# Graph attention sums: key one-hots of a quad by one comparison, a ring of nine gathered pairs

### Which function is being tuned?

```python
def _gat_conv(h_in, src, dst, eattr, W, a_src, a_dst, We, a_e, b, n_nodes):
    h = h_in @ W
    alpha_src = h @ a_src
    alpha_dst = h @ a_dst
    alpha_e = eattr @ We @ a_e
    alpha = alpha_src[src] + alpha_dst[dst] + alpha_e
    alpha = jax.nn.leaky_relu(alpha, NEG_SLOPE)
    m = jax.ops.segment_max(alpha, dst, num_segments=n_nodes)
    ea = jnp.exp(alpha - m[dst])
    denom = jax.ops.segment_sum(ea, dst, num_segments=n_nodes)
    coef = ea / denom[dst]
    out = jax.ops.segment_sum(h[src] * coef[:, None], dst, num_segments=n_nodes)
    return out + b
...
skip = x
h = _gat_conv(x, src, dst, eattr, W1, as1, ad1, We1, ae1, b1, n)
h = jax.nn.relu(h)
h = _gat_conv(h, src, dst, eattr, W2, as2, ad2, We2, ae2, b2, n)
h = jax.nn.relu(h)
h = _gat_conv(h, src, dst, eattr, W3, as3, ad3, We3, ae3, b3, n)
return h + skip
```

### Which lines change?

- One `tensor_tensor` on VectorE compares a quad's four keys, each repeated eight times, with a table of the 200 key values that is laid out as 25 x 4 x 8; the one-hots of the four chunks lie interleaved in blocks of eight. It compared each chunk's key with the 200 values by a `tensor_scalar`.
- ScalarE repeats the keys, in its loop ahead of the table's copy.
- TensorE reads each chunk's one-hots as 25 runs of eight elements, 32 elements apart.
- The ring has nine slots; three lie in the place of `xT`, which is stored to DRAM at the attention's setup and read back in the third layer into the place of `hi_hot`.
- The two subtractions that split the rows into parts are made by VectorE, the first ahead of the first one-hot of the pick phase and the second behind it. GpSimd waits for its scatters at the end of the gathers and no more ahead of them.

```diff
-SLOTS = 6
+SLOTS = 9
+OWN_SLOTS = 6
...
+    iota_quad = sb("iota_quad", [P, NT, 4, WIN], BF16)
+    hi_flat = sb("hi_hot", [P, CH * NT], U8)
+    hi_hot = hi_flat[:].rearrange("p (c h) -> p c h", h=NT)
+    x_last = hi_flat[:].bitcast(F32)[:, 0:NP]
...
             def _(sp):
+                sp.dma_start(d_xT, xT[:]).then_inc(x_kept, 16)
...
+                nc.vector.tensor_copy(iota_quad[:], iota_key[:].rearrange("p (h w) -> p h w", w=WIN)[:, :, None, :]
+                                      .to_broadcast([P, NT, 4, WIN]))
...
-            ring = kb("sum_ring", [P, SLOTS, 4 * GATHERED, ROW], BF16)
+            own_ring = kb("sum_ring", [P, OWN_SLOTS, 4 * GATHERED, ROW], BF16)
+            x_ring = xT[:].bitcast(BF16)[:, 0:(SLOTS - OWN_SLOTS) * 4 * GATHERED * ROW].rearrange(
+                "p (s c e) -> p s c e", c=4 * GATHERED, e=ROW)
...
-            key_hot = kb("sum_key_hot", [P, SUM_KEY_RING, 4, KEYS], BF16)
+            key_hot = kb("sum_key_hot", [P, SUM_KEY_RING, NT, 4, WIN], BF16)
+            key_rep = kb("sum_key_rep", [P, SUM_KEY_RING, 4, WIN], BF16)
...
+                if l == len(LAYERS) - 1:
+                    sp.wait_ge(as_moved, 1)
+                    sp.dma_start(x_last, d_xT).then_inc(x_back, 16)
...
-                nc.gpsimd.memset(row_parts[:, :, ROW - 1:ROW], 0.0)
-                pool.wait_ge(leading_made, 1)
-                nc.gpsimd.tensor_tensor(row_rest, nodes[:], part_of_row(0), ALU.subtract).then_inc(rest_made, 1)
-                pool.wait_ge(middle_made, 1)
-                nc.gpsimd.tensor_tensor(part_of_row(2), row_rest, part_of_row(1), ALU.subtract
-                                        ).then_inc(parts_split, 1)
+                nc.gpsimd.memset(row_parts[:, :, ROW - 1:ROW], 0.0).then_inc(parts_split, 1)
...
-                pool.wait_ge(scattered, 16 * NT)
+                pool.wait_ge(x_kept, 16)
                 pool.wait_ge(rows_stored, 16)
...
+                dve.wait_ge(leading_made, 1)
+                nc.vector.tensor_tensor(row_rest, nodes[:], part_of_row(0), ALU.subtract).then_inc(rest_made, 1)
                 dve.wait_ge(pick_landed[0], 16)
                 one_hot(0)
-
+                dve.wait_ge(middle_made, 1)
+                nc.vector.tensor_tensor(part_of_row(2), row_rest, part_of_row(1), ALU.subtract
+                                        ).then_inc(parts_split, 1)
...
-                    for k in range(4):
-                        nc.vector.tensor_scalar(key_hot[:, c % SUM_KEY_RING, k], iota_key[:],
-                                                key[:, 4 * q + k:4 * q + k + 1], None, ALU.is_equal
-                                                ).then_inc(key_made, 1)
+                    dve.wait_ge(rep_made, c + 1)
+                    nc.vector.tensor_tensor(
+                        key_hot[:, c % SUM_KEY_RING], iota_quad[:],
+                        key_rep[:, c % SUM_KEY_RING][:, None].to_broadcast([P, NT, 4, WIN]), ALU.is_equal
+                        ).then_inc(key_made, 1)
...
+                def key_rep_of(c):
+                    at = 4 * tabled_quad(c)
+                    if c >= SUM_KEY_RING:
+                        act.wait_ge(key_made, c - SUM_KEY_RING + 1)
+                    nc.scalar.copy(key_rep[:, c % SUM_KEY_RING],
+                                   key[:, at:at + 4][:, :, None].to_broadcast([P, 4, WIN])).then_inc(rep_made, 1)
+
                 with act.Fori(0, passes) as s:
+                    act.wait_ge(prepared, 5)
+                    for c in range(AHEAD_KEYS + 1):
+                        key_rep_of(c)
                     for c in range(TABLED):
...
+                        if c + AHEAD_KEYS + 1 < TABLED:
+                            key_rep_of(c + AHEAD_KEYS + 1)
                         act.wait_ge(built, c + 1)
...
-                                    rhs=key_hot[:, c % SUM_KEY_RING, k].rearrange("p (h w) -> p h w", w=WIN),
+                                    rhs=key_hot[:, c % SUM_KEY_RING, :, k, :],
```

More of the change, by code:

```diff
@@ L171, in gnn_kernel @@
     h_tab = dram("h_tab", [NP, ROW], BF16)
+    d_xT = dram("d_xT", [P, NP])
     xT = sb("xT", [P, NP])
@@ L896, in gnn_kernel @@
     iota_place = sb("iota_place", [P, WIN])
+    iota_quad = sb("iota_quad", [P, NT, 4, WIN], BF16)
+    hi_flat = sb("hi_hot", [P, CH * NT], U8)
+    hi_hot = hi_flat[:].rearrange("p (c h) -> p c h", h=NT)
+    x_last = hi_flat[:].bitcast(F32)[:, 0:NP]
+    x_kept, x_back = sem("x_kept", True), sem("x_back", True)
     weights = {k: sb("sb_" + k, list(t[k].shape)) for k in t
@@ L921, in gnn_kernel @@
             lo_ready = sem("lo_ready")
+            iota_made = sem("iota_made")
             lo_stored = sem("lo_stored")
@@ L946, in _ @@
                 nc.gpsimd.iota(iota_key[:], [[1, KEYS]], base=0, channel_multiplier=0,
-                               allow_small_or_imprecise_dtypes=True)
+                               allow_small_or_imprecise_dtypes=True).then_inc(iota_made, 1)
                 nc.gpsimd.iota(iota_place[:], [[1, WIN]], base=-WIN, channel_multiplier=0,
@@ L957, in _ @@
                 last.then_inc(wxx_zeroed, 1)
+                dve.wait_ge(iota_made, 1)
+                nc.vector.tensor_copy(iota_quad[:], iota_key[:].rearrange("p (h w) -> p h w", w=WIN)[:, :, None, :]
+                                      .to_broadcast([P, NT, 4, WIN]))
                 dve.wait_ge(loaded, 16 * loads)
@@ L1023, in gnn_kernel @@
     loop_share = gb("loop_share", [P, CH])
-    hi_hot = gb("hi_hot", [P, CH, NT], U8)
     link_rows = gb("link_rows", [1, 4, P])
@@ L1240, in gnn_kernel @@
         gathered = [sem(f"sum{l}_gathered{k}") for k in range(SLOTS)]
+        rep_made = sem(f"sum{l}_rep_made")
         picks_made, pair_built = sem(f"sum{l}_picks_made"), sem(f"sum{l}_pair_built")
@@ L1257, in gnn_kernel, with ring @@
             row_pair = kb("sum_row_pair", [1, GATHERED * PAIRS], I32)
-            ring = kb("sum_ring", [P, SLOTS, 4 * GATHERED, ROW], BF16)
+            own_ring = kb("sum_ring", [P, OWN_SLOTS, 4 * GATHERED, ROW], BF16)
+            x_ring = xT[:].bitcast(BF16)[:, 0:(SLOTS - OWN_SLOTS) * 4 * GATHERED * ROW].rearrange(
+                "p (s c e) -> p s c e", c=4 * GATHERED, e=ROW)
+            def ring(slot):
+                return own_ring[:, slot] if slot < OWN_SLOTS else x_ring[:, slot - OWN_SLOTS]
             pick_hot = kb("sum_pick_hot", [P, 2, 4 * GATHERED, WIN], BF16)
@@ L1296, in _ @@
                     sp.wait_ge(pass_done, 4)
-                    for made, most in ((key_made, 4 * TABLED), (parts_made, 2 * TABLED), (built, TABLED),
+                    for made, most in ((key_made, TABLED), (rep_made, TABLED), (parts_made, 2 * TABLED), (built, TABLED),
                                        (copied, TABLED), (contracted, BATCHES), (added, ADDS), (prepared, 14),
@@ L1335, in _ @@
                             nc.gpsimd.indirect_dma_start(
-                                out=ring[:, p % SLOTS, k, :], out_offset=None, in_=h_tab,
+                                out=ring(p % SLOTS)[:, k, :], out_offset=None, in_=h_tab,
                                 in_offset=bass.IndirectOffsetOnAxis(ap=at, axis=0)
@@ L1340, in _ @@
                         pool.wait_ge(gathered[k], 16 * 4 * GATHERED * len(range(k, PAIRS, SLOTS)))
+                    pool.wait_ge(scattered, 16 * NT)
                     nc.gpsimd.dma_reset()
@@ L1599, in _ @@
                 nc.scalar.copy(part_of_row(1), row_rest).then_inc(middle_made, 1)
-                act.wait_ge(parts_split, 1)
+                act.wait_ge(parts_split, 2)
                 act.dma_start(h_tab.rearrange("(t p) c -> p t c", p=P), row_parts).then_inc(rows_stored, 16)
@@ L1723, in gathered_sums @@
                                     to[:, :, at:at + WIN],
-                                    lhsT=ring[:, p % SLOTS, 4 * i + k, part * (WIDE + 1):part * (WIDE + 1) + wide],
+                                    lhsT=ring(p % SLOTS)[:, 4 * i + k, part * (WIDE + 1):part * (WIDE + 1) + wide],
                                     rhs=pick_coef[:, p % 2, :, 4 * i + k, :],
@@ L1731, in _ @@
                         b, j = c // BATCH, c % BATCH
-                        pe.wait_ge(key_made, 4 * c + 4)
+                        pe.wait_ge(key_made, c + 1)
                         pe.wait_ge(parts_made, 2 * c + 2)
@@ L1779, in _ @@
             pe.wait_ge(twice_made, 1)
+            pe.wait_ge(x_back, 16)
             for i, (k0, k1) in enumerate(FOURS):
@@ L1786, in _ @@
                                      rhs=w_last[:], start=True, stop=True)
-                    last = nc.tensor.matmul(psum[:, 3 + i % 3, at:at + P], lhsT=xT[:, k * P:(k + 1) * P],
+                    last = nc.tensor.matmul(psum[:, 3 + i % 3, at:at + P], lhsT=x_last[:, k * P:(k + 1) * P],
                                             rhs=twice[:], start=True, stop=True)
```

### Where does the old version spend its time?

How to read it: one execution, slowest core, us unless ns; L and a number is a source line. 1 busy time by engine, 2 the same in 40 slices (tenths; PEclk the granted TensorE clock), 3 DMA queues, 4 the chain that set the end, 5 groups by cost and what they waited for, 6 DMA issues and landing times. The chain is left out here.

```text
span 2468.9 us, 50956 instructions
## 1 busy us (share of the span) xinstructions
PE 1790.2 (73%) x18592; PEld 1305.5 (53%) x18592; DVE 1705.2 (69%) x5447; ACT 526.4 (21%) x920; POOL 925.6 (37%) x859
## 2 busy tenths in 40 slices
PE   3777689588748429563899875739998665699886
PEld 1333444243324228562777755627776555477765
DVE  7999711511251564688999848889998478899874
ACT  6444300211130100101333220013332200233221
POOL 2000000000010000571877727727777276477760
PEclk9999999798869855555999975569999755699987
DMA  1333300000000022683444418924443287244430
GB/s 73 112 112 115 125 1 1 0 1 0 1 0 0 7 98 69 194 273 101 114 117 115 116 50 219 287 65 116 116 116 103 72 250 233 72 120 116 112 84 27
DMA packets 130428, 241.03 MB, mean 98 GB/s; under 512 B 35487, under 2 KB 47950, under 8 KB 129358
## 3 DMA queue, kind: packets, MB, share of 16 engines
q1 hardware_dynamic: 85758, 173.53, 22.6%
q0 software_dynamic: 25440, 45.06, 7.6%
q10 hardware_dynamic: 19056, 20.23, 2.8%
HBM read 201.91 MB, written 36.82 MB: 97 GB/s over the span
## 5 line engine op out<-in xcount | busy, mean ns | idle before, releaser
L1335 POOL DMA_INDIRECT sum_ring<-h_tab,gather_row x720 | 783.5, 1088 | 373.8 <-issue 237.0
L1740 PE MATMUL psum<-sum_key_hot,sum_lo_coef 128*128 128x200 bf16 x3456 | 398.0, 265 | 63.2 <-issue 40.2
L1703 PE MATMUL psum<-sum_table,nodes 128*81 128x240 f32 x1800 | 424.3, 370 | 0.0
L1740 PEld LDWEIGHTS psum<-sum_key_hot,sum_lo_coef 128*128 128x128 f16 x3456 | 333.1, 116 | 123.0 <-DVE sum_key_hot L1476 55.7
L1633 ACT ACTIVATE sum_table<-psum 128x500 f32<-128x500 f32 x432 | 253.6, 587 | 604.1 <-PE psum L1740 598.4
L1476 DVE TENSOR_SCALAR sum_key_hot<-iota_key,scan_b 128x200 bf16<-128x200 bf16 x1728 | 362.9, 279 | 27.5 <-PE psum L1740 26.1
L1659 PE MATMUL psum<-as_parts,sum_table 128*128 128x25 bf16 x7344 | 231.5, 183 | 153.1 <-DVE sum_table L1379 152.4
L1466 DVE TENSOR_TENSOR sum_lo_coef<-sum_lo_hot,coef 128x512 f16<-128x512 f16 x864 | 322.3, 412 | 0.1
L1659 PEld LDWEIGHTS psum<-as_parts,sum_table 128*128 128x128 bf16 x7344 | 211.9, 104 | 173.0 <-issue 172.9
L1703 PEld LDWEIGHTS psum<-sum_table,nodes 128*81 128x81 f32 x1800 | 253.9, 153 | 60.4
L475 PE MATMUL psum<-adj,parts 128*128 128x512 bf16 (+1 forms) x1225 | 249.8, 360 | 0.0
(11 more groups left out here) (325 smaller groups left out, 1745.0 us busy)
## 6 DMA issues: line engine op xcount, KB each, us to landing
sum_table<-e_lo SPq DMA_DIRECT2D x204, 384.0 KB
sum_lo_hot<-d_lo SPq DMA_DIRECT2D x216, 256.0 KB
d_lo<-adj_lo_hot SPq DMA_DIRECT2D x102, 256.0 KB
sum_ring<-h_tab,gather_row POOLq DMA_INDIRECT x720
attr<-in_attr ACTq DMA_DIRECT2D x6, 1088.0 KB
h_tab<-sum_table ACTq DMA_DIRECT2D x3, 1525.0 KB
xT<-in_xT ACTq DMA_DIRECT2D x1, 1562.5 KB, 7.6
temp<-in_x SPq DMA_DIRECT2D x6, 256.0 KB, 5.6
```

The source lines that it names most:

```text
L1335: nc.gpsimd.indirect_dma_start(out=ring[:, p % SLOTS, k, :], out_offset=None, in_=h_tab, in_offset=bass.IndirectOffsetOnAxis(ap=at, axis=0 ...
L1703: last = nc.tensor.matmul(psum[0:WIDE + 1, OUT_BANK + b % 2, 0:BATCH * REG], lhsT=nodes[:, h, 0:WIDE + 1], rhs=table[:, b % 2, h].rearrang ...
L1740: last = nc.tensor.matmul(to[:, :, at:at + WIN], lhsT=lo_coef[:, c % COEF_RING, part, :, k], rhs=key_hot[:, c % SUM_KEY_RING, k].rearrange ...
```

### What were the times without the change?

| | before |
|---|---|
| time, median of 3 runs | 2471.67 us (2469.52 to 2472.34) |
| the profiled execution's own time | 2470.59 us |
| its span | 2468.9 us |
| TensorE (PE) busy | 1790.2 us, 73% |
| VectorE (DVE) busy | 1705.2 us, 69% |
| GpSimd (POOL) busy | 925.6 us, 37% |
| ScalarE (ACT) busy | 526.4 us, 21% |
| TensorE's mean granted clock | 0.817 of full speed |

### What happened to the run time?

Slower: a run takes 1.7% more time than it did.

The changed kernel takes 2513.9 us (median of 4 runs, 2510.59 to 2517.18) where the kernel before takes 2472.01 (median of 4). The ratio is 1.0169, with a 95% interval of 1.0149 to 1.0188: slower by 1.7%. The forecast was 2410 us.

A forecast was written before the change was run, and what follows sets the result against it. It held that TensorE would bound the three sum loops once VectorE and GpSimd were relieved: 2471.7 - 75 + 6 + 3 + 4, about 2410 us, between 2380 and 2448; faster 0.83, same 0.04, slower 0.13.

The forecast's parts named there:

- the one on the larger ring: Sum loops: nine pairs gathered ahead instead of six take 24 issues of 1.3 to 1.4 us out, about 32 us.
- TensorE alone would then set the loop's length: Sum loops: TensorE's busy 250 us remains; 258 us per loop expected for 283, a gain of 75 in all.
- The comparison's own 0.57 us: Sum loops: one 128x800 comparison per quad takes 0.57 us, as in the adjacency phase, replacing four of 0.21.
- VectorE's saving of 117 us: Sum loops: the single comparison takes 0.27 us from VectorE per quad, 39 per loop, 117 in all.
- the strongest rival: Sum loops: TensorE reads keys in runs of eight 0.08 us slower per matmul, 276 us, near 2690; slower overall 0.13.
- The small terms: Outside the loops' gain: losses of 6, 3 and 4 us for first key copies, row split and storing xT.
- ScalarE's first copies of the keys: Start of each sum loop: first keys wait behind the coefficients' copy, about 2 us a layer, 6 in the sum.
- the split of the rows by VectorE: Ahead of the picks: row parts hold VectorE, net loss about 1 us a layer, 3 in the sum.
- storing `xT`: Attention's setup: storing xT to DRAM costs perhaps 4 us, once.
- The comparisons stretched beside GpSimd's split: Pick phases: comparisons stretched to 4.21 us beside GpSimd's split become short again, offsetting part of VectorE's split.

### Why was the prediction wrong?

The forecast was 2410 us, 62 below the time before, and the measured time, 2513.9, was 42 above it.

**The main cause** is that the one large key comparison slows GpSimd's gather issues (an issue is the instruction by which GpSimd starts one gather), and the sum loops wait for gathers. An issue went from 1.09 us to 1.26 on average (720 of them, 125 us), and TensorE's waits ahead of its matmuls on gathered rows went from 36 us to 87 over the three loops. With the four small comparisons put back and all the rest of the change kept, an issue took 1.10 us and the kernel took 2459.42 us, 0.6% faster than before. With the large comparison alone (and the copies of the keys by ScalarE that it needs) put into the kernel before, one run took 2556.36 us, 83 more. With half of the later gathers left out, the changed kernel took 2391.62 us in one run and a sum loop 246 us, for 289.

**The step that failed** is the one on the larger ring. With nine pairs gathered ahead in place of six, the prediction let 24 gather issues of 1.3 to 1.4 us leave each sum loop, about 32 us, and held that TensorE alone would then set the loop's length, at 258 us. It took the cost of a gather issue over from a kernel in which VectorE ran other instructions. The profile before had GpSimd busy or between issues for 266 of 282 us of the middle loop. At the old cost 168 issues would have left it at 233 us; but the cost rose by 0.25 us for each of them (1.33 us in the first loop, 223 us in all; 1.08 before), which is 42 us, so that with the 0.3 us between issues GpSimd needed about 274 us, more than the 258 of the forecast. The loops took 866 us and not 774.

**Which property of the comparison does it** is shown only in part. It is not the number of VectorE's busy microseconds, which fell by 100, nor its fast rate: with repeated keys in f32 the comparison ran at 0.99 us in place of 0.57, an issue took 1.50 us, and the kernel 2700.93. The four small comparisons read one tile and a scalar for each partition; the large one reads two tiles in SBUF, as the coefficient products around it do. Then VectorE goes from one such instruction to the next, with only a short add (one input from PSUM) between. An issue that takes 0.94 us when short lasted 4.22 in the trace, through two such adds. With one additional comparison of 128 elements with a scalar, whose result nobody reads, ahead of the large one, the issues fell to 1.19 us and the kernel to 2467.42, although VectorE had 107 us more to do.

The Trainium skill's page "SBUF — State Buffer", section "Who interferes with whom", says that a VectorE instruction with two SBUF inputs contends with a GpSimd instruction that reads SBUF, because its second input comes through a read interface which the two share. These runs agree, if a gather's issue reads its row numbers from their tile in SBUF: 1.09 us beside four comparisons with a scalar, 1.26 and 1.50 beside one of two tiles. The same section infers that such an instruction leaves the making of descriptors alone; for these indirect gathers the measured stalls say otherwise. Two inputs from SBUF are not the whole account, though. In 34 of the 55 long issues the stall ends where a coefficient product hands over to the pair's one-hot, and that one-hot (the comparison for a pair of gathered quads) reads two SBUF tiles as well; why an issue gets through there and often not at the add was not tested. Nor was the number of instructions held fixed: four comparisons became one, and no run made four small comparisons with two SBUF inputs each.

**What was right.** The comparison's own 0.57 us was right, and VectorE's saving of 117 us in it (363 to 246). TensorE reads runs of eight elements, 64 bytes apart, as fast as a contiguous operand: its 3,456 matmuls are busy 402 us for 398, so the strongest rival, that it would read them at little more than half the rate for a time near 2690, did not come about. The larger ring does what it was priced at: with it and the small comparisons GpSimd's issues in the first loop take 231 us from the first to the last, for 265. But a loop gained only 12 us on average by it: in the middle loop's 272 us TensorE was busy 250 and VectorE 249, and the long waits for gathered rows were gone, which leaves the hand-over between these two as its limit.

**The small terms.** The forecast had 13 us against the gain: 6 for ScalarE's first copies of the keys, 3 for the split of the rows by VectorE, 4 for storing `xT`. ScalarE's first copies delay the first matmul of a sum loop (the first table) by 3 us a layer where 2 were forecast; with the small comparisons back, the time from the last one-hot of the pick phase, which stands ahead of the loop, to the first table is 42 us again in the first layer, for 44.5. The split by VectorE delays the picks: they wait for ScalarE's rows, and the first one-hot comes 5 to 6 us later in layers two and three, while the picks themselves take 3 us less. That is 2.7 us a layer net and not 1. The comparisons stretched beside GpSimd's split became short, as forecast; one a layer still takes 3.24 us, beside GpSimd's clearing of the accumulator. Storing `xT` cost nothing that shows, where 4 us were forecast: with the split given back to GpSimd the first layer's picks start at 1002.8 us, for 1002.4 before. What was overlooked is reading it back: it stands in front of the store of the scores in the third layer, between whose issue and the next load 11.0 us pass instead of 3.0; with the reading back moved behind the coefficients' copies, the third layer's stretch from the last one-hot to the first table was 7 us shorter. In all these parts cost 25 us where 13 were forecast.

### What carries over to other kernels?

When an engine off the arithmetic path (here GpSimd with indirect gathers) fills a loop almost from end to end, price a change of VectorE's instructions by what it does to that engine's issues, not by VectorE's own time. The kinds of operand, and how long VectorE goes from one instruction with two SBUF inputs to the next, are what to look at first by these runs, though they don't separate the two from the number of instructions. Four small comparisons with a scalar can be better than one fast comparison of two tiles, and a change that mixes a good part (the ring of nine, 0.6% faster with the rest of the change around it) with a bad one should be timed in its parts.

### What did the runs show of the hardware?

- A gather issue on GpSimd takes 0.94 us at the least. Beside the large comparison single issues lasted 5.3 us (1.26 on average), and with that comparison slowed to 0.99 us by repeated keys in f32 they lasted 12.1 us (1.50 on average).
- During a wait of 7.5 us at TensorE its granted clock fell from 1.00 to 0.50. Over the first sum loop, with eight waits at the gathered pairs (30.6 us in all), the mean was 0.93; before the change, with four (9.8 us), it was 0.98.
- A VectorE instruction more, 0.25 us for each of 432 quads, made the changed kernel faster by 1.7%, while the gather issues fell from 1.26 to 1.19 us.
- TensorE reads a moving operand of 200 bf16 elements in 25 runs of eight at 0.116 us a matmul (402 us over 3,456), as fast as a contiguous one (0.115).
